# A transformer block on one core: the work of bank 7 placed second in a tick, the maxima turned at other ticks, the parts of Q and K stored by dimension, the norms at other ticks

## What was changed

`into_bank7` moves on TensorE from behind the third head's scores to behind the second's, ahead of `times_v`; on ScalarE the eviction of bank 7 moves from behind the third exponential to ahead of it. The turn of group 1 moves from tick 7 to tick 4 and that of group 3 from tick 20 to 21; the fourth part of V moves from 16 to 20, the outputs y from 21, 22, 24, 25 to 22, 24, 25, 27. The lists of units are new (with the same 192 in all: 74, 72 and 46 where it was 72, 74 and 46; ticks 0 to 4 hold 22 where they held 20). The norms are spread over other ticks, store and load of the residual come 2 ticks later, and the bias is added in 4 ticks in place of 8. The parts of Q and K lie in DRAM as (part, group, dimension, head, row), which takes the columns of Wqkv in another order and a shuffle over 4 in place of 1; a load of a band then reads 8 KB in a row for each partition in place of four stretches of 2 KB. The copy of an output chunk waits only for the stores of that chunk.

```diff
@@ -57,17 +57,18 @@
 PAST, NOW, NEXT, LATER = -1, 0, 1, 2
 
 
-BANK7 = {0: ("rope", NEXT, 0), 1: ("v", NEXT, 0), 3: ("rope", NEXT, 1), 5: ("wo", PAST, 0), 6: ("rope", NEXT, 2),
-         7: ("turn", NOW, 1), 8: ("wo", PAST, 1), 9: ("rope", NEXT, 3), 10: ("v", NEXT, 1), 11: ("wo", PAST, 2),
-         12: ("wo", PAST, 3), 13: ("v", NEXT, 2), 14: ("ln2", PAST, 0), 15: ("ln2", PAST, 1), 16: ("v", NEXT, 3),
-         18: ("ln2", PAST, 2), 19: ("ln2", PAST, 3),
-         20: ("turn", NOW, 3), 21: ("y", PAST, 0), 22: ("y", PAST, 1), 23: ("rope", NEXT, 4), 24: ("y", PAST, 2),
-         25: ("y", PAST, 3), 26: ("rope", NEXT, 5), 29: ("rope", NEXT, 6), 32: ("rope", NEXT, 7),
+BANK7 = {0: ("rope", NEXT, 0), 1: ("v", NEXT, 0), 3: ("rope", NEXT, 1), 4: ("turn", NOW, 1), 5: ("wo", PAST, 0),
+         6: ("rope", NEXT, 2), 8: ("wo", PAST, 1), 9: ("rope", NEXT, 3), 10: ("v", NEXT, 1), 11: ("wo", PAST, 2),
+         12: ("wo", PAST, 3), 13: ("v", NEXT, 2), 14: ("ln2", PAST, 0), 15: ("ln2", PAST, 1), 18: ("ln2", PAST, 2),
+         19: ("ln2", PAST, 3),
+         20: ("v", NEXT, 3), 21: ("turn", NOW, 3), 22: ("y", PAST, 0), 23: ("rope", NEXT, 4), 24: ("y", PAST, 1),
+         25: ("y", PAST, 2), 26: ("rope", NEXT, 5), 27: ("y", PAST, 3), 29: ("rope", NEXT, 6), 32: ("rope", NEXT, 7),
          34: ("turn", NEXT, 0), 35: ("xn", LATER, 0), 36: ("xn", LATER, 1), 37: ("xn", LATER, 2),
          38: ("xn", LATER, 3)}
 
-BANK7_0 = {t: use for t, use in BANK7.items() if t not in (20, 34, 35, 36)}
-BANK7_0 |= {27: ("turn", NOW, 3), 34: ("xn", LATER, 0), 35: ("xn", LATER, 1), 36: ("turn", NEXT, 0)}
+BANK7_0 = {t: use for t, use in BANK7.items() if t not in (4, 21, 34, 35, 36)}
+BANK7_0 |= {7: ("turn", NOW, 1), 27: ("turn", NOW, 3), 34: ("xn", LATER, 0), 35: ("xn", LATER, 1),
+            36: ("turn", NEXT, 0)}
 
 
 def live(b):
@@ -114,11 +115,11 @@
 
 
 UNITS_V = 2
-UNITS_F = {(1, 0): 3, (4, 0): 0, (1, 1): 1, (2, 0): 1, (3, 0): 2}
+UNITS_F = {(1, 0): 3, (4, 0): 0, (1, 1): 0, (2, 0): 3, (3, 0): 1}
 N_F = 2 * UNITS_V + sum(UNITS_F[i[2:]] for i in FFN[:-1])
 
-UNITS_L = [2, 3, 4, 6, 1, 4, 5, 1, 1, 6, 1, 6, 8, 0, 2, 2, 7, 6, 5, 2]
-UNITS_T = [7, 2, 3, 8, 0, 4, 0, 0, 9, 0, 1, 7, 1, 2, 4, 4, 8, 5, 5, 4]
+UNITS_L = [5, 1, 4, 5, 2, 4, 5, 2, 0, 6, 2, 4, 6, 3, 6, 2, 6, 5, 5, 1]
+UNITS_T = [8, 4, 4, 6, 0, 7, 0, 0, 7, 0, 1, 6, 1, 2, 3, 5, 6, 4, 4, 4]
 N_L, N_T = sum(UNITS_L), sum(UNITS_T)
 assert N_F + N_L + N_T == AB
 N_0 = 72
@@ -153,10 +154,12 @@
           42: (3, slice(CW, T))}
 
 STACKS = [(17, NEXT, 0), (20, NEXT, 1), (0, NOW, 2), (3, NOW, 3)]
-STATS, AGGR, RSTD, APPLY = 20, 24, 25, 27
-OUT_STORE, RES_LOAD, BO = 27, 30, 32
-
-LN2_RSTD, LN2_APPLY = {10: 0, 14: 1}, {11: 0, 12: 2, 15: 4, 16: 6}
+
+STATS, AGGR, RSTD = {20: range(3), 21: range(3, 6), 22: range(6, 8)}, 23, 24
+APPLY = {25: range(1), 26: range(1, 3), 29: range(3, 5), 32: range(5, 7), 33: range(7, 8)}
+OUT_STORE, RES_LOAD, BO = 29, 32, 35
+
+LN2_RSTD, LN2_APPLY = {10: 0, 14: 1}, {11: 0, 12: 2, 16: 4, 17: 6}
 
 
 def den_part(n):
@@ -189,8 +192,8 @@
         def sem(name):
             return ctx.enter_context(nc.semaphore(name))
 
-        q_dram = nc.dram_tensor("q_parts_dram", (C, 3, T), BF16, kind="Internal").ap()
-        k_dram = nc.dram_tensor("k_parts_dram", (C, 3, T), BF16, kind="Internal").ap()
+        q_dram = nc.dram_tensor("q_parts_dram", (3, NG, D, HG, T), BF16, kind="Internal").ap()
+        k_dram = nc.dram_tensor("k_parts_dram", (3, NG, D, HG, T), BF16, kind="Internal").ap()
         o_dram = nc.dram_tensor("heads_dram", (H, 32, T), F32, kind="Internal").ap()
         r_dram = nc.dram_tensor("recip_dram", (H, T), F32, kind="Internal").ap()
 
@@ -366,19 +369,18 @@
                 dram = (q_dram, k_dram)[which]
                 sp.wait_ge(rp_p1, 8 * b + u + 1)
                 sp.wait_ge(rp_p2, 8 * b + u + 1)
-                sp.dma_start(dram[tile * P:(tile + 1) * P, :, c * CW:(c + 1) * CW],
-                             parts[:, u % 2]).then_inc(p_st[u % 2], 16)
+                dst = dram[:, 2 * tile:2 * tile + 2, :, :, c * CW:(c + 1) * CW]
+                sp.dma_start(dst.rearrange("p g d j t -> (g d j) p t"), parts[:, u % 2]).then_inc(p_st[u % 2], 16)
 
             def load_stack(b, g, bands):
                 if live(b - 1):
                     sp.wait_ge(s_mm, exp_at(b - 1, NS * g + NS - 1, HG - 1))
                 for n in range(2):
                     sp.wait_ge(p_st[n], 16 * (4 * b + 2 * (g // 2 + 1)))
-                for r in bands:
-                    for st, dram, part in ((KS, k_dram, K_PARTS[r]), (QS, q_dram, Q_PARTS[r])):
-                        src = dram[g * HG * D:(g + 1) * HG * D, part, :]
-                        sp.dma_start(st[D * r:D * (r + 1), g, :, :],
-                                     src.rearrange("(j d) t -> d j t", d=D)).then_inc(stk[g], 16)
+                for m in bands:
+                    for stack, dram, part in ((KS, k_dram, K_PARTS[m]), (QS, q_dram, Q_PARTS[m])):
+                        sp.dma_start(stack[D * m:D * (m + 1), g, :, :].rearrange("d j t -> d (j t)"),
+                                     dram[part, g].rearrange("d j t -> d (j t)")).then_inc(stk[g], 16)
 
             def shift(b, g):
                 sp.wait_ge(p_ord, (NG * b + g + 1) * 4)
@@ -520,10 +522,10 @@
                     split_shift(*turned)
                 if live(b) and t % NS in DIAG:
                     causal(b, t)
-                if live(b) and BO <= t < BO + TB:
-                    n = t - BO
+                if live(b) and BO <= t < BO + TB // 2:
                     pool.wait_ge(r_ld, 16 * (b + 1))
-                    g.tensor_tensor(res[:, n], res[:, n], bo_s[:], ALU.add).then_inc(r_bo, 1)
+                    for n in (2 * (t - BO), 2 * (t - BO) + 1):
+                        g.tensor_tensor(res[:, n], res[:, n], bo_s[:], ALU.add).then_inc(r_bo, 1)
                 if live(b + PAST) and t in LN2_RSTD:
                     c = LN2_RSTD[t]
                     std(2 * (b + PAST) + c, 1, slice(4 * c, 4 * c + 4), n2_mv, n2_rs)
@@ -600,16 +602,16 @@
                     n, f = LN2_APPLY[t], b + PAST
                     for q in (n, n + 1):
                         apply(2 * f + n // 4 + 1, 1, res, q, n2_rs, n2)
-                if live(b + LATER) and APPLY <= t < APPLY + TB:
-                    apply(b + LATER + 1, 0, xn, t - APPLY, n1_rs, n1)
+                if live(b + LATER):
+                    for q in APPLY.get(t, ()):
+                        apply(b + LATER + 1, 0, xn, q, n1_rs, n1)
 
             def copy_out(b, step):
                 g, c = step // NS, STEPS[step % NS][0]
                 act.wait_ge(pv, pv_at(b, step, 1))
-                if c == 0:
-                    for m, (of, _) in enumerate(STORES.values()):
-                        if of == (g - 1) % NG and (g > 0 or live(b - 1)):
-                            act.wait_ge(o_st[m], 16 * (b + (g > 0)))
+                for m, (of, q) in enumerate(STORES.values()):
+                    if of == (g - 1) % NG and (g > 0 or live(b - 1)) and q.start <= c * CW < q.stop:
+                        act.wait_ge(o_st[m], 16 * (b + (g > 0)))
                 a.activation(osb[:, c * CW:(c + 1) * CW], ps[:, 6, :], ACT.Copy).then_inc(o_free, 1)
 
             def exponential(b, step, h):
@@ -637,9 +639,9 @@
                 if live(b):
                     exponential(b, t, 1)
                 norms(b, t)
+                from_bank7(b, t)
                 if live(b):
                     exponential(b, t, 2)
-                from_bank7(b, t)
                 if live(b):
                     exponential(b, t, 3)
 
@@ -713,7 +715,7 @@
                     if 8 * b + u > 0:
                         dve.wait_ge(rp_rot, 8 * b + u)
                     dve.wait_ge(prep_ev, prep_at(b, "rope", u))
-                    v.stream_shuffle(swp[:], raw[:, (8 * b + u) % 3], [d ^ 1 for d in range(32)]).then_inc(v_ord, 1)
+                    v.stream_shuffle(swp[:], raw[:, (8 * b + u) % 3], [d ^ HG for d in range(32)]).then_inc(v_ord, 1)
                     dve.wait_ge(v_ord, 2 * (8 * b + u) + 1)
                     v.tensor_tensor(swp[:], swp[:], sin_s[:, c * CW:(c + 1) * CW], ALU.mult)\
                         .then_inc(v_ord, 1)
@@ -780,10 +782,10 @@
             def norms(b, t):
                 f = b + LATER
                 if live(f):
-                    if STATS <= t < STATS + 4:
+                    if t in STATS:
                         dve.wait_ge(x_ld, 16 * (f + 1))
-                        for q in range(2):
-                            block_stats(0, xn, 2 * (t - STATS) + q)
+                        for q in STATS[t]:
+                            block_stats(0, xn, q)
                     if t == AGGR:
                         aggregate(0, range(TB), TB * (f + 1), n1_mv)
 
@@ -978,6 +980,7 @@
                 units(share(k, 4, 0))
                 if live(b):
                     scores(b, t, 1)
+                into_bank7(b, t)
```

(12 more changed lines are left out.)

## The program it belongs to

```python
# x (8, 1024, 256), 16 heads of 16
def block(x):
    x = x + attn(layernorm(x))
    x = x + ffn(layernorm(x))
    return x

def attn(x):
    q, k, v = split_heads(x @ Wqkv)
    q, k = rope(q), rope(k)                      # pairs of neighbouring dimensions are rotated
    att = softmax(causal(q @ k.T * 16 ** -0.5))
    return merge_heads(att @ v) @ Wo + bo

def ffn(x):
    gf = global_net(x.mean(axis=1))              # three layers
    out = x
    for _ in range(3):
        tf = sigmoid(gelu(gelu(gelu(out @ w1 + b1) @ w2 + b2) @ w3 + b3) @ w4 + b4)
        coupling = 0.1 + adaptive_range * (0.7 * gf + 0.3 * tf - 0.5) * 2.0
        out = out + coupling * twist(out)
    return out
```

## Baseline

| | before |
|---|---|
| median of 3 runs (lowest to highest) | 1863.8 us (1855.31 to 1865.44) |
| profiled execution, time and span | 1863.64 us, span 1861.9 us |
| PE busy | 1578.7 us, 85% of the span |
| DVE busy | 1238.7 us, 67% |
| ACT busy | 1090.8 us, 59% |
| POOL busy | 585.9 us, 31% |
| mean granted TensorE clock | 0.942 of full speed |
| DMA moved | 140.57 MB, the queue's packets 37.8% of 16 engines' span |

### Its profile

How to read it: one execution, slowest core, us unless ns; L and a number is a source line. 1 busy time by engine, 2 the same in 40 slices (tenths; PEclk the granted TensorE clock), 3 DMA queues, 4 the chain that set the end, 5 groups by cost and what they waited for, 6 DMA issues and landing times.

```text
span 1861.9 us, 25697 instructions
## 1 busy us (share of the span) xinstructions
PE 1578.7 (85%) x8384; PEld 660.8 (35%) x8384; DVE 1238.7 (67%) x3476; ACT 1090.8 (59%) x2167; POOL 585.9 (31%) x878
## 2 busy tenths in 40 slices
PE   3479798898889988898888988898898998698866
PEld 1123233443334333443334333443334432243232
DVE  2388587668866787577876687667875678476123
ACT  2136476655856477565756467665766566465733
POOL 3534253401633035411543026420534026110300
PEclk9679899999999999999999999999999999899978
DMA  2716725342373235441373234650463223500300
GB/s 83 124 39 93 127 69 91 77 80 33 109 110 72 46 82 107 91 89 24 113 108 75 51 66 105 102 97 13 115 101 78 41 59 104 81 24 1 104 12 23
DMA packets 103030, 140.57 MB, mean 75 GB/s; under 512 B 14192, under 2 KB 66544, under 8 KB 102896
## 3 DMA queue, kind: packets, MB, share of 16 engines
q1 hardware_dynamic: 102896, 138.92, 37.8%
HBM read 87.23 MB, written 50.86 MB: 74 GB/s over the span
## 4 chain that ended last, share of the span: by engine, by line
PE 58%; DMA 11%; ACT 10%; DVE 9%; POOL 6%; issue 4%; SPq 2%; ACTq 0%; POOLq 0%; DVEq 0%
PE ps L848 56%; DMA heads_dram<-osb 4%; ACT prob L621 4%; DMA recip_dram<-den 4%; DVE ps L741 3%; DVE mx L745 2%; DMA xn<-in_x 2%; ACT prob L674 1%; POOL raw L486 1%; DMA QS<-shp 1%; POOL rot L494 1%; ACT osb L613 1%; PE ps L902 1%; POOL prob L514 1%; POOL res L526 1%
## 5 line engine op out<-in xcount | busy, mean ns | idle before, releaser
L621 ACT ACTIVATE prob<-ps 128x512 f32<-128x512 f32 (+1 forms) x1280 | 645.0, 560 | 201.1 <-PE ps L848 197.7
L741 DVE CUSTOM_DVE_ANT_0 ps<-ps,mask 128x128 f32<-128x128 f32 (+3 forms) x1024 | 481.8, 515 | 294.5 <-PE ps L848 293.0
L848 PE MATMUL ps<-KS,QS 96*128 96x512 bf16 (+3 forms) x1536 | 465.8, 340 | 65.4 <-DVE mx L741 20.8
L848 PE MATMUL ps<-QS,KS 99*128 99x512 bf16 (+3 forms) x1536 | 443.9, 340 | 82.8 <-ACT prob L621 43.0
L514 POOL TENSOR_SCALAR_AFFINE_SELECT prob<-prob 128x256 f32<-128x256 f32 (+1 forms) x384 | 190.6, 499 | 983.5 <-ACT prob L621 983.0
L745 DVE TENSOR_REDUCE mx<-ps 128x1 f32<-128x512 f32 x512 | 326.4, 684 | 90.9 <-PE ps L848 89.4
L848 PE MATMUL ps<-prob,V 128*32 128x512 f32 (+3 forms) x3072 | 327.5, 514 | 48.1 <-ACT osb L613 35.6
L848 PEld LDWEIGHTS ps<-KS,QS 96*128 96x128 bf16 x1536 | 141.3, 99 | 420.9 <-DVE mx L741 164.3
L848 PEld LDWEIGHTS ps<-QS,KS 99*128 99x128 bf16 x1536 | 142.8, 100 | 289.7 <-ACT prob L621 166.7
L848 PE MATMUL ps<-oT,w_s 128*128 128x512 f32 x384 | 188.5, 614 | 0.0
L848 PE MATMUL ps<-prob,w_s 64*128 64x256 f32 (+2 forms) x576 | 159.4, 478 | 25.1 <-ACT prob L674 24.2
(11 more groups left out here) (86 smaller groups left out, 1455.5 us busy)
## 6 DMA issues: line engine op xcount, KB each, us to landing
KS<-k_parts_dram SPq DMA_DIRECT2D x192, 128.0 KB, 7.2
QS<-q_parts_dram SPq DMA_DIRECT2D x192, 128.0 KB, 7.7
q_parts_dram<-parts SPq DMA_DIRECT2D x32, 384.0 KB, 3.3
k_parts_dram<-parts SPq DMA_DIRECT2D x32, 384.0 KB, 2.9
heads_dram<-osb SPq DMA_DIRECT2D x24, 512.0 KB, 3.8
xn<-in_x SPq DMA_DIRECT2D x8, 1024.0 KB, 8.3
res<-in_x SPq DMA_DIRECT2D x8, 1024.0 KB, 6.9
out_y<-res SPq DMA_DIRECT2D x8, 1024.0 KB, 8.3
```

Source lines behind the costliest of these rows:

```text
L621: a.activation(prob[:, buffer(b, step, pair), h % 2, 0:w], ps[:, s_bank(n), 0:w], ACT.Exp, scale=float(D) ** -0.5).then_inc(s_free, 1)
L741: v.tensor_tensor_reduce(out=bank, in0=bank, in1=mask[:, off:off + w], scale=1.0, scalar=NEG, op0=ALU.add, op1=ALU.max, accum_out=mx[:, g ...
L848: return t_.matmul(dst, lhsT, rhs, start=first, stop=last)
```

## Expected

Where the change acts, TensorE was taken to set the pace, with short stops once a frame. The sum was 1863.8 - 30 - 10 - 5 + 18, about 1837 us, with a range of 1808 to 1864.

## Measured

Run time went up by 3.7%.

The changed kernel takes 1931.77 us, median of 4 runs (1927.71 to 1937.17), against 1859.55 us (median of 4) before. The ratio is 1.0373, with a 95% interval of 1.0329 to 1.0417: 72 us more, where 27 us less was forecast.

What follows compares the result with a forecast made beforehand.

Steps and rivals of the forecast that it cites:

- The step that failed: Evicting bank 7 while TensorE multiplies with V was to bring some 5 us more.
- The way to the other side: VectorE behind in ticks 0 to 4, turn delays heads 4 us, tick 11 keeps 4 us: about 1875 us; slower, chance 0.09.
- the 1 to 2 us that the sum had allowed for: PE may wait for the turn at tick 4, about 1 to 2 us a frame; part of 18 us of costs.
- The early turn: At tick 10 of seven frames, group 1's scores would nearly stop waiting for the shifted maxima: about 30 us saved.
- The shorter wait of the copy: The copy of chunk 0 no longer waits for the late store of chunk 1: taken as 10 us saved.
- stops on masked units at tick 11: Reciprocals come no sooner, so tick 10's normalization and tick 11's projection meet part of the old stop: 1 us a frame.

## Looking back

### Why the prediction was wrong

**The main cause.** The kernel got 72 us slower because TensorE now asks for PSUM bank 7 behind the second head's scores of a tick, while VectorE still empties the bank only at the start of the tick after its use, behind the units (the products for the row maxima) of the tick before. At the next use after an output projection or an output y, TensorE stands still until VectorE's addition into res is through: 69.7 us of such stops, 9.3 us before. With the work of bank 7 put back behind the third head's scores and the rest of the change kept, the kernel took 1855.96 us, and the stops were 9.8 us. With the old kernel and only the place changed it took 1940.87 us, with 66.8 us of stops. With the changed kernel and VectorE's eviction moved into the same tick it took 1868.52 us, with 8.4 us of stops: 61 us of stops less, 63 us of time less. The place costs 75 to 76 us in either kernel (76 to 78 by the ratios to the kernel of before timed beside each), and the late eviction is 63 of them (66 by the ratios).

**The step that failed.** The prediction saw in the new place only evictions that could overlap with the multiplication with V, and gave it a gain of 5 us. That fits the uses that ScalarE evicts, ahead of its third exponential in the same tick. It did not ask about the uses of the bank that VectorE evicts, eight a frame (four projections, four outputs), in the tick that follows. The term had the wrong sign: 76 us of loss in place of 5 us of gain. It could have been read ahead of time from the program: VectorE's `from_bank7(b, t - 1)` opens tick t, and TensorE's next use is in tick t. In the old place that use had one more head's scores, the multiplication with V and two quarters of the tick's units ahead of it. The addition takes 0.68 us, and units stand ahead of it on VectorE, the unmasked ones at 0.68 us each. With the work between taken away, the stops in the frames averaged 1.25 us (61.3 us in 49). The profile of before gave little warning: 0.9 us in 6 such stops in the frames, and the other 8.3 us behind the last scores.

The Trainium skill, in Perfetto Trace Analysis, section Matmuls, says that independent groups of matmuls should rotate through different PSUM banks, so that the evacuation of one overlaps the matmuls of the next. The trace agrees: seven kinds of work share bank 7 here, by the program's waits its evictions can overlap only with matmuls into other banks, and with part of those moved behind the next use the stops went from 9.3 to 69.7 us. No run gave this work more banks.

**The way to the other side.** It was forecast as VectorE falling behind in ticks 0 to 4 and the turn, second in its tick, holding up the heads: 1875 us. Its mechanism was of the right kind, TensorE held up at bank 7, but for the wrong work. TensorE's stops for the turn were 14.5 us in 14 waits, about 2 us a frame. That is the 1 to 2 us that the sum had allowed for, not the 4 us of this path, and it was 0.4 us in all with bank 7 in its old place.

**The early turn.** The prediction had the shift of group 1 leave SyncE ahead of the wait for the reciprocals' store, and 30 us saved. The stop did vanish. Of the 32.6 us before, 27.1 us in seven waits were this stop, and 5.5 us were another, in the first frame ahead of tick 20, which stayed (6.8 us). So the term was worth 27 us and not 30. But the new list, which ends the units of group 1 in tick 3 where it was tick 5, also begins group 2's in tick 5 in place of tick 8, and that group's stack (its Q and K) is loaded in ticks 0 to 2. TensorE now meets the load before it has landed (11.80 us from issue to landing in one such frame): 41.2 us of stops in place of 18.4, and 68.9 us where bank 7 doesn't slow ticks 0 to 4. This was missed: the prediction priced the density of the new list and not the data that its units read. The time of a tick, from one first exponential to the next's, mean of frames 1 to 6, shows the swap: ticks 9 and 10 together took 13.6 us before and 8.0 us with bank 7 in its old place; tick 5 went from 5.0 to 12.1 us.

**The shorter wait of the copy.** Taken at 10 us. ScalarE's 14.9 us in 7 waits on the store of the heads are gone, and TensorE's on the copy fell from 35.6 to 2.7 us (17.1 with the old place). How much of it reached the end can't be told from these runs.

**The sum of the rest.** For everything but bank 7's place the prediction's terms gave 22 us less. With the place undone the kernel measured 0.9956 of before, some 8 us less. With seven units moved from tick 5 to ticks 6 and 7 as well it was 0.9896, 1841.32 us, some 19 us less, so much of the missing gain sat in the stack load. Two costs still stood in that kernel: 17 us of stops on the stack load beyond the start's, and 14.0 us of stops on masked units at tick 11, where VectorE was waiting for the reciprocals (23.9 us there). The prediction had named the second and put it at 1 us a frame; the stops were 2 us a frame.

**What stays open.** Of the 76 us, some 13 us remained when VectorE evicted in the same tick (1868.52 against 1855.96 us). The turn's 14.7 us of stops in that kernel would be enough, but no run took them away alone. Whether eight kilobytes in a row made the stack loads faster or slower was not tried by itself either. And the stops are not the whole of the time lost: in the profiled executions the span rose by 73.5 us, TensorE's idle time by 30.0 us (283.2 to 313.2, span less busy time) and its busy time by 43.5 us. The matmuls themselves did not run longer in sum: counts times mean durations add up to 3657 us before and 3662 us after. So nearly all of the 43.5 us is overlap between neighbouring matmuls' records that was lost; where it was lost is not shown, and the ends of these records are modelled.

The clock is not the cause. The mean granted clock was 0.942 of full speed before and 0.949 after. The matmuls of the output projection did take 448 ns on average in place of 406, 65 of 256 at half the full clock where it had been 24, but in the fastest kernel of all (1841.32 us) they took 437 ns, and 55 ran at half the full clock.

Two numbers that stood ahead of the prediction were read wrongly. A frame is not some 197 us long but 213 us before and 224 us after, from the starts of the exponentials. And what starts at 77 us are the first units; the first scores start at 137 us.

### What to carry to other kernels

Before moving an engine's use of a shared PSUM bank forward, list for each use who empties the bank and at which place of its own program; the slack is the work that TensorE has ahead of its next use once that eviction can start, and it has to be counted for each evicting engine. If the use moves, the eviction has to move with it: that one line was worth 63 us here. And when work is drawn forward to end a wait, look at what data the work behind it reads, and when that lands.

### What the runs showed of the hardware

A load of a band in 16 stretches of 8 KB landed no sooner than one in 64 stretches of 2 KB: a median of 8.0 us for K and 8.6 us for Q after, 7.2 and 7.7 us before; in the kernel that differs from before only in bank 7's place, with the old stretches, 7.5 and 8.0 us, and in the changed kernel with that place undone 7.9 and 8.6 us. Since the loads also met other traffic, this shows only that the longer stretches brought no visible gain.

In the changed kernel TensorE's added idle time was less than half of the time lost. In the profiled executions its idle time rose by 30.0 us and its busy time by 43.5 us, while the durations of its 8384 matmuls added up to nearly the same, 3657 and 3662 us. A higher busy time here meant less overlap between matmuls, not more work.
